# Causal attention: where the mask is added to the scores

**Profiler page.** How to read it: one execution, slowest core, us unless ns; L and a number is a source line. 1 busy time by engine, 2 the same in 40 slices (tenths; PEclk the granted TensorE clock), 3 DMA queues, 4 the chain that set the end, 5 groups by cost and what they waited for, 6 DMA issues and landing times.

```text
span 4081.0 us, 85487 instructions
## 1 busy us (share of the span) xinstructions
PE 3795.8 (93%) x25410; PEld 2800.5 (69%) x25410; DVE 2736.1 (67%) x7231; ACT 2795.7 (69%) x6309; POOL 2135.3 (52%) x3037
## 2 busy tenths in 40 slices
PE   3479999999999999999999999979999999999998
PEld 3346777777777777777777777768677677777765
DVE  5645777777777777777777777753675666666653
ACT  2356777777777777777777777745566666666765
POOL 1206777777777777676767676760321312303345
PEclk8679999999999999999999999989999999999999
DMA  4362000000000000000000000048656656566575
GB/s 117 116 188 74 20 25 20 20 24 21 22 23 20 24 21 20 24 21 23 22 20 24 21 20 25 19 175 278 198 182 191 197 185 193 189 197 196 168 200 125
DMA packets 348642, 372.44 MB, mean 91 GB/s; under 512 B 37600, under 2 KB 310096, under 8 KB 346448
## 3 DMA queue, kind: packets, MB, share of 16 engines
q1 hardware_dynamic: 315136, 325.35, 25.9%
q0 software_dynamic: 17408, 22.04, 2.2%
q10 hardware_dynamic: 15952, 23.29, 1.6%
HBM read 282.17 MB, written 88.41 MB: 91 GB/s over the span
## 4 chain that ended last, share of the span: by engine, by line
PE 73%; DVE 10%; ACT 6%; issue 3%; POOL 0%; DMA 0%; ACTq 0%; DVEq 0%; SPq 0%; POOLq 0%
PE psum L1370 13%; PE psum L1309 8%; PE psum L2246 6%; PE psum L1387 6%; PE psum L2229 3%; PE psum L2231 3%; PE psum L2230 3%; PE psum L1403 3%; PE psum L1355 2%; ACT at_high L1229 2%; DVE at_low L1116 2%; PE psum L1435 2%; PE psum L1372 2%; PE psum L2241 2%; PE psum L1379 2%
## 5 line engine op out<-in xcount | busy, mean ns | idle before, releaser
L1370 PE MATMUL psum<-at_qk 128*128 128x256 f32 (+1 forms) x2048 | 914.2, 528 | 6.9
L1108 DVE TENSOR_REDUCE at_nmax<-psum 128x2 f32<-128x256 f32 (+1 forms) x1024 | 562.3, 549 | 516.5 <-PE psum L1372 516.5
L1229 ACT ACTIVATE at_high<-psum 128x256 f16<-128x256 f32 (+1 forms) x1024 | 512.6, 501 | 369.4 <-PE psum L1387 369.4
L1220 ACT ACTIVATE at_prob<-psum,at_nmax 128x128 f32<-128x128 f32 (+1 forms) x2048 | 752.0, 427 | 2.9 <-DVE at_nmax L1108 2.8
L1116 DVE SCALAR_TENSOR_TENSOR at_low<-psum,at_high 128x256 f16<-128x256 f32 (+1 forms) x1024 | 566.9, 554 | 92.0 <-ACT at_high L1229 44.6
L1387 PEld LDWEIGHTS psum<-eye,at_prob 128*128 128x128 f32 x3072 | 367.4, 141 | 229.6 <-issue 126.9
L1049 POOL TENSOR_TENSOR at_k_sin<-at_k_tok,sin 128x128 f32<-128x128 f32 x256 | 116.7, 456 | 759.6 <-ACT at_k_tok L1234 759.6
L1387 PE MATMUL psum<-eye,at_prob 128*128 128x128 f32 x3072 | 502.8, 273 | 0.0
L1777 POOL DMA_INDIRECT d_rows<-stage,mo_idx x256 | 261.8, 1023 | 320.7 <-DVE mo_idx L2081 231.8
L1840 ACT ACTIVATE mo_yT<-psum,mo_wf 128x512 f32<-128x512 f32 x168 | 116.0, 690 | 399.1 <-PE psum L2246 396.1
L1403 PE MATMUL psum<-at_vals,at_high 128*128 128x99 bf16 x3072 | 370.3, 210 | 1.9 <-DVE at_low L1116 1.9
(11 more groups left out here) (287 smaller groups left out, 9689.1 us busy)
## 6 DMA issues: line engine op xcount, KB each, us to landing
mo_wr<-d_w SPq DMA_DIRECT2D x168, 768.0 KB, 4.2
mo_row<-d_rows SPq DMA_DIRECT2D x104, 272.0 KB, 4.6
mo_wf<-d_w SPq DMA_DIRECT2D x168, 132.0 KB, 4.3
stage<-d_rows SPq DMA_DIRECT2D x8, 2176.0 KB, 11.1
d_o<-at_o SPq DMA_DIRECT2D x128, 128.0 KB, 1.9
mo_o_tok<-d_o ACTq DMA_DIRECT2D x12, 1024.0 KB, 8.2
d_w<-mo_parts SPq DMA_DIRECT2D x16, 768.0 KB
d_vs<-se_vals SPq DMA_DIRECT2D x8, 1056.0 KB, 5.9
```

Of the source, the lines that this page charges most:

```text
L1108: nc.vector.tensor_reduce(nmax[:, u, :], S[u % 2][:, 0:2 * unit_keys(u)].rearrange("p (a k) -> p a k", a=2), AX.X, ALU.max, negate=True).t ...
L1220: last = nc.scalar.activation(prob[:, u % 2, k * n:(k + 1) * n], S[u % 2][:, k * n:(k + 1) * n], ACT.Exp, bias=nmax[:, u, k:k + 1])
L1229: nc.scalar.activation(high[:, u % 2, 0:n], PT[u % 2][:, 0:n], ACT.Copy, scale=WEIGHT_SCALE).then_inc(high_ready, 1)
L1370: nc.tensor.matmul(out, qk[:, h, t * P:(t + 1) * P], qk[:, base:base + h + 2:h + 1, 0:n], start=True, stop=False)
```

**Timings so far.**

- median of 3 runs: 4079.25 us (4077.82 to 4083.96)
- the profiled execution's own time: 4082.97 us
- its span in the profile: 4081.0 us
- TensorE: products, weight loads: busy 3795.8 us (93%), 2800.5 us (69%)
- VectorE: busy 2736.1 us (67%)
- ScalarE: busy 2795.7 us (69%)
- GpSimd: busy 2135.3 us (52%)
- mean granted clock of TensorE: 0.969 of full

**Computes.**

```
s = jnp.einsum('bhqd,bhkd->bhqk', q, k) * scale
if causal:
    mask = jnp.tril(jnp.ones((Tq, Tk), dtype=bool))
    s = jnp.where(mask, s, jnp.finfo(s.dtype).min)
return jnp.einsum('bhqk,bhkd->bhqd', jax.nn.softmax(s, axis=-1), v)
...
a1 = _attn(q, k1, v1, causal=True)
a2 = _attn(q, ks, vs, causal=False)
a3 = _attn(q, kw, vw, causal=True)
out = g[:, 0] * a1 + g[:, 1] * a2 + g[:, 2] * a3
```

**Modification.** The second product, which added the mask to the scores within the bank (identity times mask, accumulated), goes. VectorE adds the mask to the last 128 keys of both branches, in place in the bank, before it takes the row maximum, and waits on its own addition in between.

```diff
@@ attention
+    masked = sem("at_masked")
...
             def unit_max(i, s, u):
                 dve.wait_ge(s_ps, UNITS * i + u + 1)
-                nc.vector.tensor_reduce(nmax[:, u, :],
-                                        S[u % 2][:, 0:2 * unit_keys(u)].rearrange("p (a k) -> p a k", a=2),
-                                        AX.X, ALU.max, negate=True).then_inc(nmax_ready, 1)
+                n = unit_keys(u)
+                both = S[u % 2][:, 0:2 * n].rearrange("p (a k) -> p a k", a=2)
+                nc.vector.tensor_tensor(both[:, :, n - P:n], both[:, :, n - P:n],
+                                        st.causal[:].unsqueeze(1).to_broadcast([P, 2, P]), ALU.add).then_inc(masked, 1)
+                dve.wait_ge(masked, UNITS * i + u + 1)
+                nc.vector.tensor_reduce(nmax[:, u, :], both, AX.X, ALU.max, negate=True).then_inc(nmax_ready, 1)
...
                 nc.tensor.matmul(out, qk[:, h, t * P:(t + 1) * P], qk[:, base:base + h + 2:h + 1, 0:n], start=True,
-                                 stop=False)
-                nc.tensor.matmul(out[:, :, n - P:n], st.eye16[:],
-                                 st.causal[:].unsqueeze(1).to_broadcast([P, 2, P]), start=False,
                                  stop=True).then_inc(s_ps, 1)
```

**Outcome.** Run time went up by 1.8%.

The changed kernel takes 4155.16 us (median of 4 runs, 4154.54 to 4160.19) against 4081.47 us for the kernel before in the same session: 73.7 us more, a ratio of 1.0184 with a 95% interval of 1.0166 to 1.0202. The profiled execution took 4155.73 us, its span is 4153.7 us, and the mean granted clock of TensorE is 0.969, as before.

A forecast was written before the change was run, and what follows sets the result against it. TensorE was taken to pace the attention stage, except in VectorE's gapless run mid-group. 166 us of delay less 71 us saved made about 95 us more, shaded down to 4160 us, range 4065 to 4240 us.

The forecast's parts named there:

- The place: VectorE's additions fit into its idle time waiting for scores, except in a gapless run mid-group, about 1429 to 1436 us.
- The step that failed first: In VectorE's gapless run, three additions ahead of L1175 delay TensorE's next products by 1.3 us, 166 us over 128 groups.
- The step that failed second: On TensorE, the mask product saved in the other five units of each group gives back 5/8 of 113, 71 us.
- The sum: 166 us of delay against 71 us saved: about 95 us more, forecast a little less for delay made up next group.
- The strongest way to the other side: Products waiting on VectorE have slack, weighting being issued one unit later; nearly all 113 us return, 3975 us; faster given 0.17.

**Why the prediction was right in its sum and not in its terms.**

**What made the kernel slower.** A group of four heads has eight units (0 to 7, one for each head and half of its queries) and so eight additions. Two of them, those of units 6 and 7, stand on VectorE between its subtraction of the chosen keys' maxima and the transposed probabilities for which TensorE waits. In the changed kernel VectorE works there without a gap, and they lengthen this part from 3.08 to 3.75 us, 0.67 us in each of 128 groups, 86 us. TensorE's dropped products give back only 0.11 us per group, 14 us. The difference is 72 us; 73.7 us were measured.

**The place.** The prediction said that the additions fall into VectorE's idle time except in a gapless run in the middle of each group. That held in the main: with the additions in units 0 to 4 alone and the product kept in the others the kernel took 4071.2 us, 7 less than before; with the additions in units 5 to 7 alone it took 4173.6, 95 more.

**The step that failed first: three additions push TensorE back, by 1.3 us per group, 166 us.** What the runs showed is two additions, 0.67 us per group and 86 us. The first of the three stands ahead of the subtraction, and that does not end earlier without it: in the kernel before it ends 0.28 us after two products of GpSimd (which combine the parts of the group before), and in the changed one, where VectorE gets to it 0.26 us sooner in the group, again 0.28 us after them. The addition of unit 5 fills time in which VectorE would have stood waiting. The other two are 2 x 0.46 us of work from start to start (425 ns and a short wait), of which some 0.25 us fall into a wait for ScalarE that was there before: VectorE's last operation ahead of the transposed probabilities started 0.52 us behind the one ahead of it, and starts 0.27 us behind it now.

**The step that failed second: the dropped mask product comes back in five of eight units, 71 us.** What came back is 0.11 us per group, 14 us. With the product left out and no addition put in, the kernel took 4065.0 us, 13 less than the 4078.3 of before. TensorE is 0.52 us per group earlier when the scores of unit 5 are done, but the group then waits for GpSimd, whose rotations of the next keys and queries start only 0.11 us earlier, the time of one product. That this work of GpSimd sets the pace there was shown by moving its end out of the way: with the mask left out and GpSimd's two products held until the subtraction was done, the kernel took 4014.3 us, 51 less, and the subtraction fell from 953 to 425 ns. Its groups are 0.65 us shorter than in the kernel before, of which 0.53 us are the earlier start of the subtraction and 0.11 us its shorter time. So the time of the five products does come back, but only with GpSimd out of the way. The prediction looked at VectorE and TensorE and does not mention GpSimd, which is busy for 52% of the span; its work lies in one unbroken stretch of about 11 us from the rotation of the keys to the two products, and a stretch is what a group waits for.

**The sum.** Both terms were too large, by 80 and by 57 us, and they cancel for the most part: 95 forecast from the terms, lowered to about 80 in the number given (4160), 74 measured. That the number came out so close is luck. The reason given for the lowering, that some delay would be made up in the next group, was not what happened: group after group takes the same time. A first reading of the traces before and after made the same mistake as the prediction. It divided the group at the end of the scores of unit 5, with 0.52 us less up to there and 1.07 us more behind, and that gives the right sum also.

**The strongest way to the other side** was that slack takes up the additions and nearly all 113 us of TensorE come back, 3975 us. Even with no mask at all the kernel stays at 4065 us, and at 4014 us with GpSimd's products held besides, so this was not to be had by moving the mask alone.

**What to carry to other kernels.**

Before work is taken from the busiest engine, find the next step at which it meets other engines and ask which of them comes last there. Here TensorE came to it 0.52 us earlier and the group gained 0.11 us, since GpSimd came last. Look at the unbroken stretch of work of each engine, not only at its busy share. Work given to an engine costs by its place in that engine's order: in this kernel five additions well ahead of the meeting point were free and two behind it cost 0.67 us a group. When two divisions of a period explain the same sum, run each half of the change alone before believing either.

**What was not expected of the hardware.**

VectorE's subtraction of the chosen keys' maxima, which has both operands in SBUF, did not end before GpSimd's two products on SBUF data did when it met them. In the kernel before, by shape:

```profile
L1169 DVE TENSOR_TENSOR at_off<-at_s,at_max 128x256 f32<-128x256 f32 x125 | 67.2, 538 | 4.3
```

It takes 425 ns with GpSimd's products held back, 538 in the kernel before, 684 in the changed one and 953 with no mask; in these last three its end keeps 0.27 to 0.29 us behind GpSimd's products, whenever it started. The splitting of the next inputs, also with both operands in SBUF, shows the same: 425 ns in the changed kernel, against 1196 in the changed kernel with GpSimd's products held until the subtraction is done, where it met GpSimd's delayed work:

```profile
L1157 DVE TENSOR_TENSOR at_xn_low<-at_xnT,at_xn_high 128x256 fp32r<-128x256 f32 x30 | 35.9, 1196 | 1.0
```

The Trainium skill, on the page "SBUF — State Buffer", section "Who interferes with whom", says that a VectorE instruction with two SBUF inputs contends with a GpSimd instruction that reads SBUF. This case's traces agree: 425 ns without GpSimd's products beside it, 538 to 953 ns with them. The additions of the mask, which read one operand from the bank, keep their 425 to 426 ns throughout.

TensorE's clock fell to half (1.2 in place of 2.4 GHz) after a wait of about 2 us ahead of the product with the chosen values, in 19 groups of the changed kernel with GpSimd's products held: granted clock 0.50 from 381.6 to 383.5 us, and the scores took 1.86 us in place of 0.94. Twelve waits of the same 2.12 us in this kernel were not followed by a fall; what decides between them is not shown here. In the changed kernel itself TensorE's waits at that place were at most 1.3 us between 700 and 2600 us, and the groups show no such lengthening.
